# Windowed attention by 32x32 score tiles, causal attention two heads at a time, and weights loaded into the place of used ones

### What is the reference?

```python
x = x + _L0_attn_a_ref(...)      # A: bucket attention and an MLP
x = x + _L0_ffn_ref(...)         # F: local attention and an MLP, twice
x = x + _L0_attn_b_ref(...)      # M: selective scan and eight experts
x = x + _L0_ffn_ref(...)         # F
x = x + _L1_attn_a_ref(...)      # C: windowed attention, 16 heads of 8
x = x + _L1_ffn_ref(...)         # H: sixteen routed experts
x = x + _L1_attn_b_ref(...)      # D: causal attention, 16 heads of 64
x = x + _L1_ffn_ref(...)         # H

def _L1_attn_a_ref(hidden_states, ...):          # H = 16, D = 8, WIN = 32, STRIDE = 128
    gw = jnp.einsum('bghd,bshd->bhgs', q[:, :1], k) * scale      # the first token, all keys
    gctx = jnp.einsum('bhgs,bshd->bghd', jax.nn.softmax(gw, axis=-1), v).reshape(b, 1, e)
    starts = jnp.arange(num_windows) * STRIDE                    # 2 windows per sequence
    widx = starts[:, None] + jnp.arange(WIN)
    aw = jnp.einsum('bwqhd,bwkhd->bwhqk', ql[:, widx], kl[:, widx]) * scale
    ctx = jnp.einsum('bwhqk,bwkhd->bwqhd', jax.nn.softmax(aw, axis=-1), vl[:, widx])
    local = zeros.at[:, flat].add(ctx)
    return jnp.concatenate([gctx, local], axis=1) @ Wo + bo

def _L1_attn_b_ref(x, ...):                      # 16 heads of 64, 256 tokens
    scores = jnp.where(causal, jnp.einsum('bpih,bqih->bipq', q, k) / 8, -100000.0)
    z = jnp.einsum('bpih,biqp->bqih', v, jax.nn.softmax(scores, axis=-1))
    return jnp.einsum('bqih,ihm->bqm', z, W_O) + b_O
```

### Which lines change?

The causal stage gets a function that handles two heads of a pair together and all eight sequences in one pass. The windowed stage gets one with a 32x32 tile for each head and window, and a separate path for the eight first tokens. Their weights, and with them padded copies for the windowed stage (each head's 8 channels in a place of 32), are loaded once the stages before are done with theirs.

```diff
+def causal_attention(net, src, dst, mask, wq, wk, wv, wo, bq, bk, bv, bo):
...
+    SCORES, TURN, MIX = 1, 3, 5
+    turns = units + MIX + 2
...
+                def scores(u):
...
+                    for j in range(2):
+                        out = sc[:, b, j, 0:384].rearrange("p (b n) -> p b n", b=3)[:, 0:3:2, :]
+                        pe.matmul(out, net.ident16[:, :], diagonal, start=True, stop=False,
...
+                    for q, a, z in tiles():
+                        for j in range(2):
+                            half = slice(64 * j, 64 * j + 64)
+                            last = pe.matmul(sc[:, b, j, a:z], qk[half, u % 3, 0, q * P:(q + 1) * P],
+                                             qk[half, u % 3, 1, 0:z - a], start=False, stop=(q == 1),
...
+                def mix(u):
...
+                    for k, a, z, at in ((0, 0, 2 * P, 0), (1, 2 * P, 3 * P, P)):
+                        for j in range(2):
+                            last = pe.matmul(side_ps[64 * j:64 * j + 64, at:at + z - a],
+                                             v_sb[:, r % 2, k, (2 * c + j) * D_DIM:(2 * c + j + 1) * D_DIM],
+                                             turned[:, u % 3, j, a:z], start=(k == 0), stop=(k == 1),
...
+                for t in range(turns):
+                    if t < units:
+                        project(t)
+                    if 0 <= t - MIX < units:
+                        mix(t - MIX)
+                    if 0 <= t - SCORES < units:
+                        scores(t - SCORES)
+                    if closes(t) is not None:
+                        project_out(closes(t))
+                    if t < units:
+                        project_v(t)
+                    if 0 <= t - TURN < units:
+                        turn(t - TURN)
...
+            def _(pool):
+                for u in range(units):
+                    pool.wait_ge(s.sums_turned, u + 1)
+                    for j in range(2):
+                        for q, a, z in tiles():
+                            last = pool.tensor_scalar(probs[:, u % 4, j, a:z], probs[:, u % 4, j, a:z],
+                                                      sums[:, u, j, q:q + 1], 1.0, ALU.mult, ALU.mult)
...
+                def maxima(u):
+                    dve.wait_ge(s.scores_ready, u + 1)
+                    for q, a, z in tiles():
+                        last = dve.tensor_reduce(neg_max[:, u, :, q], sc[:, u % 2, :, a:z], AX, ALU.max, negate=True)
...
+                for t in range(turns):
+                    if t < units:
+                        read_projection(t)
+                    if 0 <= t - MIX < units:
+                        copy_out(t - MIX)
+                    if 0 <= t - SCORES - 1 < units:
+                        turn_sums(t - SCORES - 1)
+                    if 0 <= t - SCORES < units:
+                        maxima(t - SCORES)
+                    if closes(t) is not None:
+                        add_out(closes(t))
+                    if t < units:
+                        read_v(t)
+                    if 0 <= t - TURN < units:
+                        copy_low(t - TURN)
...
+def window_attention(net, src, dst, wq, wk, wv, wo, bq, bk, bv, bo, q_rows, k_rows, o_rows, bq_rows, bk_rows):
...
+    quads, W, wins = 4, 32, 2
+    cols = SEQS * wins * W
...
+                def scores(c):
...
+                    for n in range(SEQS * wins):
+                        for g in range(4):
+                            head, at = slice(W * g, W * g + A_DIM), slice(W * n, W * n + W)
+                            last = pe.matmul(sc[W * g:W * g + W, c % 2, at], q_win[head, c, at], k_win[head, c, at],
...
+                def mix(c):
...
+                    for n in range(SEQS // 2):
+                        for g in range(4):
+                            for r in range(4):
+                                rows = slice(W * r, W * r + W)
+                                head = 4 * c + g
+                                last = pe.matmul(op[W * g:W * g + A_DIM, r, c * P + W * n:c * P + W * n + W],
+                                                 v_win[rows, n, head * A_DIM:(head + 1) * A_DIM],
+                                                 turned[rows, c, n, W * g:W * g + W],
...
+                scores(0)
+                project("kg0", wk, src[:, 0:cols])
+                project("kg1", wk, src[:, cols:2 * cols])
+                project("q_first", wq, firsts(src), SEQS)
+                scores(1)
...
+                for b in range(4):
+                    values(f"v{b}", lambda n, b=b: src[:, (4 * b + n) * P:(4 * b + n + 1) * P])
...
+                for r in range(SEQS):
+                    last = pe.matmul(out[W * (r % 4):W * (r % 4) + W, (r // 4) * LEN:(r // 4 + 1) * LEN],
+                                     q_heads[:, r, :], k_all[:, r * LEN:(r + 1) * LEN], start=True, stop=True,
...
-        net.weights = {g: net.sbuf(f"w_{g}", [P, width[g]]) for g in COLS if g not in "ehq"}
+        net.weights = {g: net.sbuf(f"w_{g}", [P, width[g]]) for g in "kmg"}
+        for one, other in ("ac", "fd", "eh"):
+            net.weights[one] = net.weights[other] = net.sbuf(f"w_{one}{other}", [P, max(width[one], width[other])])
...
+            if st == "A":
+                load_after("c")
...
+            if st == "F" and st not in stages[n + 1:]:
+                load_after("d")
```

More of the change, by code:

```diff
@@ L57 @@
     "g": dict(gate=E2, bias=E2),
-    "c": dict(wq=P, wk=P, wv=P, wo=P, bq=1, bk=1, bv=P, bo=1),
+    "c": dict(wq=P, wk=P, wv=P, wo=P, bq=1, bk=1, bv=P, bo=1, q_rows=512, k_rows=512, o_rows=512, bq_rows=4,
+              bk_rows=4),
     "d": dict(wq=1024, wk=1024, wv=1024, wo=1024, bq=8, bk=8, bv=1024, bo=1),
@@ new lines, in window_attention, with windows, firsts, side @@
+def window_attention(net, src, dst, wq, wk, wv, wo, bq, bk, bv, bo, q_rows, k_rows, o_rows, bq_rows, bk_rows):
+    nc = net.nc
+    quads, W, wins = 4, 32, 2
+    cols = SEQS * wins * W
+    keys = LEN // P
+    scale = A_DIM ** -0.5
+    s = net.signals("window", [
+        "cleared", "cut", "biased", "side_ready", "side_read", "side_taken", "zeroed", "scores_ready", "shifted",
+        "exps_done", "summed", "scaled", "mixed", "out_copied", "first_ready", "first_max", "first_exps", "first_summed",
+        "first_scaled", "first_masked", "steps", "pool_steps"])
+    SIDE = ["q0", "k0", "q1", "k1", "q2", "k2", "q3", "k3", "vw", "kg0", "kg1", "q_first", "kg2", "kg3", "v0", "v1",
+            "v2", "v3", "first", "t0", "t1", "t_first", "t2", "t3", "first_out", "out"]
+    by_act = {"k0", "k1", "k2", "k3", "kg0", "kg1", "kg2", "kg3", "first", "t_first"}
+    place = {name: n for n, name in enumerate(SIDE)}
+    nth = {name: sum((other in by_act) == (name in by_act) for other in SIDE[:n + 1]) for name, n in place.items()}
+    with ExitStack() as ctx:
+        xw = net.sbuf("t_xw", [P, SEQS, wins, W], ctx=ctx)
+        q_win = net.sbuf("t_qwin", [P, quads, cols], ctx=ctx)
+        k_win = net.sbuf("t_kwin", [P, quads, cols], ctx=ctx)
+        v_win = net.sbuf("t_vwin", [P, SEQS // 2, P], ctx=ctx)
+        k_all = net.sbuf("t_kall", [P, TOK], ctx=ctx)
+        v_all = net.sbuf("t_vall", [P, TILES, P], ctx=ctx)
+        q_first = net.sbuf("t_qfirst", [P, SEQS], ctx=ctx)
+        q_heads = net.sbuf("t_qheads", [P, SEQS, W], ctx=ctx)
+        probs = net.sbuf("t_probs", [P, 2, cols], ctx=ctx)
+        turned = net.sbuf("t_turned", [P, quads, SEQS // 2, P], ctx=ctx)
+        neg_max = net.sbuf("t_negmax", [P, quads, SEQS * wins], ctx=ctx)
+        sums = net.sbuf("t_sums", [P, quads, SEQS * wins], ctx=ctx)
+        o_win = net.sbuf("t_owin", [P, quads, SEQS // 2, P], ctx=ctx)
+        f_probs = net.sbuf("t_fprobs", [P, 2, LEN], ctx=ctx)
+        f_max = net.sbuf("t_fmax", [P, 2], ctx=ctx)
+        f_sums = net.sbuf("t_fsums", [P, 2], ctx=ctx)
+        f_turned = net.sbuf("t_fturned", [P, 2, keys, P], ctx=ctx)
+        f_own = net.sbuf("t_fown", [P, SEQS, A_HEADS], ctx=ctx)
+        f_out = net.sbuf("t_fout", [P, SEQS], ctx=ctx)
+        nothing = net.sbuf("t_nothing", [P, P], BF16, ctx=ctx)
+        side_ps = net.psum("t_side", [P, 2, cols], ctx)
+        sc = net.psum("t_sc", [P, 2, cols], ctx)
+        op = net.psum("t_op", [P, 4, cols], ctx)
+        ident = net.w("k", "ident")
+        def windows(t):
+            return t.rearrange("p (s w t) -> p s w t", w=wins, t=P)[:, :, :, 1:1 + W]
+        def firsts(t):
+            return t.rearrange("p (s t) -> p s t", t=LEN)[:, :, 0]
+        def side(name):
+            return side_ps[:, place[name] % 2, :]
+        with nc.Block(no_gpsimd_drain=True) as block:
+            @block.tensor
+            def _(pe):
+                def take(name):
+                    if place[name] >= 2:
+                        old = SIDE[place[name] - 2]
+                        pe.wait_ge(s.side_taken if old in by_act else s.side_read, nth[old])
+                    return side(name)
+                def project(name, w, x, width=cols):
```

(270 more changed lines are left out.)

155 lines of the change are left out of this document (152 added, 3 removed).

### What does the profiler show before the change?

One profiled execution on the slowest core, in us unless ns is written; L12 is line 12 of the kernel. 1 busy time (PEld: TensorE's weight loads), 2 busy tenths in 40 slices (PEclk: granted clock), 3 DMA queues, 4 the chain that ended last, 5 costly groups with the idle time before them and its releaser, 6 DMA issues. The chain is left out here.

```text
span 3287.3 us, 47270 instructions
## 1 busy us (share of the span) xinstructions
PE 2805.7 (85%) x15424; PEld 1924.2 (59%) x15424; DVE 2194.4 (67%) x4230; ACT 1573.3 (48%) x4329; POOL 1365.0 (42%) x1102
## 2 busy tenths in 40 slices
PE   7988798798678777699979879798599899997798
PEld 5987465465333223477736546577377677675677
DVE  5766485575488678577768477566567677675576
ACT  4434665565534333455556556554355422232455
POOL 1221563563153334377746366244177300000576
PEclk8989898899786786899979989998699999998899
DMA  4000000000000000100010000000134000000243
GB/s 203 2 2 1 1 2 1 1 2 1 0 0 0 0 0 0 38 28 26 14 61 2 1 1 2 0 2 0 27 103 126 29 1 1 1 1 1 66 128 103
DMA packets 9977, 80.40 MB, mean 24 GB/s; under 512 B 1640, under 2 KB 1640, under 8 KB 2280
## 3 DMA queue, kind: packets, MB, share of 16 engines
q1 hardware_dynamic: 9744, 77.49, 7.3%
HBM read 76.10 MB, written 1.38 MB: 24 GB/s over the span
## 5 line engine op out<-in xcount | busy, mean ns | idle before, releaser
L346 POOL TENSOR_TENSOR e_hr<-e_hidden,e_hh 128x512 fp32r<-128x512 f32 x392 | 539.7, 1378 | 250.0 <-ACT e_hh L314 249.9
L788 ACT ACTIVATE t_probs<-t_sc,t_negmax 128x128 f32<-128x128 f32 (+3 forms) x640 | 263.8, 416 | 487.8 <-DVE t_negmax L884 486.5
L363 DVE TENSOR_TENSOR e_acted<-e_acted,e_spread 128x512 f32<-128x512 f32 x304 | 257.2, 846 | 165.5 <-ACT e_acted L326 162.8
L326 ACT ACTIVATE e_acted<-e_gate 128x512 f32<-128x512 f32 x328 | 196.2, 598 | 306.9 <-PE e_gate L248 306.7
L340 POOL TENSOR_TENSOR e_wr<-w_experts,e_wh 128x384 fp32r<-128x384 f32 x82 | 84.0, 1025 | 577.7 <-ACT e_wh L308 577.7
L884 DVE TENSOR_REDUCE t_negmax<-t_sc 128x1 f32<-128x128 f32 (+3 forms) x640 | 214.8, 352 | 121.7 <-PE t_sc L684 111.5
L1100 PE MATMUL t_pp<-w_f,G 128*128 128x512 f32 x448 | 249.8, 648 | 41.6 <-ACT G L1178 22.0
L1493 POOL TENSOR_TENSOR m_hc<-m_state,m_c 128x1024 f32<-128x1024 f32 x64 | 158.9, 2485 | 294.1 <-DVE m_state L1556 287.4
L838 POOL TENSOR_TENSOR t_kone<-t_qk,w_k 128x512 f32<-128x512 f32 x128 | 131.9, 1043 | 328.9 <-DVE t_qk L862 191.7
L371 DVE TENSOR_TENSOR e_hidden<-e_acted,e_up 128x512 f32<-128x512 f32 x328 | 225.5, 687 | 61.5 <-PE e_up L248 36.0
L314 ACT ACTIVATE e_hh<-e_hidden 128x512 fp32r<-128x512 f32 x392 | 244.9, 625 | 10.0 <-DVE e_hidden L371 5.2
(11 more groups left out here) (249 smaller groups left out, 6797.9 us busy)
## 6 DMA issues: line engine op xcount, KB each, us to landing
e_spread<-shares_dram SPq DMA_DIRECT2D x24, 1024.0 KB, 4.6
e_spread<-shares_dram SPq DMA_DIRECT2D x8, 896.0 KB, 5.6
w_experts<-w_e_dram SPq DMA_DIRECT2D x1, 6144.0 KB, 37.0
e_spread<-shares_dram SPq DMA_DIRECT2D x8, 768.0 KB, 5.5
e_spread<-shares_dram SPq DMA_DIRECT2D x8, 640.0 KB, 5.6
w_experts<-w_h_dram SPq DMA_DIRECT2D x1, 4800.0 KB, 14.3
e_spread<-shares_dram SPq DMA_DIRECT2D x8, 512.0 KB, 5.9
w_f<-w_f_dram SPq DMA_DIRECT2D x1, 3465.0 KB, 17.3
```

What stands on the lines that cost most here:

```text
L326: act.activation(out[:, n % 2, :], gate_ps[:, n % 2, :], func, **bias).then_inc(done, 1)
L346: pool.tensor_tensor(hid_rest[:, n % 3, :], hidden[:, n % 2, :], hid_high[:, n % 3, :].bitcast(F32), ALU.subtract).then_inc(s.hidden_rest, 1)
L363: dve.tensor_tensor(acted[:, n % 2, :], acted[:, n % 2, :], cut(spread[:, b % 2, :], g), ALU.mult).then_inc(s.weighted, 1)
L788: last = act.activation(probs[0:rows, h % 3, at:at + w], sc[0:rows, h % 2, at:at + w], ACT.Exp, bias=neg_max[0:rows, h, n:n + 1], accum_ou ...
```

### How long did it take before?

| what | us |
|---|---|
| median of 3 runs (lowest, highest) | 3291.02 (3289.93, 3295.18) |
| the profiled execution, and its span | 3289.11, 3287.3 |
| busy over the span: TensorE, DVE, ACT, POOL | 2805.7, 2194.4, 1573.3, 1365.0 |
| windowed stage, first projection to last add | 2145.0 to 2304.0 |
| causal stage, first projection to last add | 2595.7 to 3007.0 |
| causal, TensorE, start to start: mask of 384 columns, 6 mix records, 2 turns of the output, V by 512, projections by 256 (4 records) | 0.26, 0.62, 0.22, 0.86, 0.87 |
| causal, DVE, one instruction: read q, read k, maxima of 128 and of 256, copy of 384 turned, copy of 256 | 0.483, 0.475, 0.291, 0.414, 0.547, 0.424 |
| causal, ACT: exponents of 128 and of 256, and the read of each sum | 0.367, 0.464, 0.196 |

### What was predicted before the run?

TensorE was taken to set the pace in both attentions, with DVE nearly as full in the changed causal stage. Savings of 102 us (causal) and 67 us (windowed) gave 3291 - 102 - 67 = 3122 us, range 3070 to 3190.

### Faster or slower?

New time over old: 0.9335, so faster.

| | us |
|---|---|
| before, median (lowest, highest) | 3292.12 (3289.93, 3295.18) |
| after, median (lowest, highest) | 3074.36 (3070.77, 3080.57) |
| ratio, 95% interval | 0.9335, 0.9319 to 0.9351 |
| span of the profiled execution, before and after | 3287.3, 3074.2 |

What follows compares the result with a forecast made beforehand.

Steps and rivals of the forecast that it cites:

- TensorE sets the pace in both stages: Both attentions: TensorE is busy 410.4 of 426 us (causal) and 154.5 of 178 us (windowed); DVE waits for it.
- Heads on opposite halves of the array overlap: Causal stage: two heads' scores on opposite row halves take 0.85 instead of 1.7 us, mixes on column halves 0.7 instead of 1.24.
- The causal stage saves 102 us: Causal stage: a pair falls from about 6.2 to 4.7 us; 64 pairs with fill and drain make 313 us, from about 415.
- that case: Causal stage, if halves don't overlap: a pair costs 5.8 us, the stage saves only 35 us, and the kernel takes 3189 us.
- The windowed stage's small products take 53 to 63 us: Windowed stage: 512 tiny matmuls of two records each, at 52 to 62 ns a record, take 53 to 63 us.
- The forecast's strongest way to a slower kernel: No overlap and 130 ns or more per tiny record: windowed stage 172 us, causal pair 6.4, kernel about 3298 us; slower: 0.03.
- The rest of the windowed stage takes 39 us: Windowed stage: projections, all tokens' keys and values, first tokens and turns about 31 us; start, tail and handovers 8 us.
- Nothing waits for weights: Both attention stages: weights arrive long before use, so nothing waits there.

### Why was the prediction right, and where it missed?

The main cause of the 218 us: products that use only part of TensorE's array now run at the same time on different parts, and there is less work per head. With the overlap of the causal stage's score and mix products and of the windowed stage's small products taken away, and everything else as changed, the kernel took 3180.3 us against 3074.4 us with it and 3292.1 us before. So overlap gives about 106 us and the rest of the change about 112 us. The stages divide this unequally. Of the 107.7 us saved in the causal stage 82.0 are overlap. Of the 102.2 us saved in the windowed stage only 26.1 are; the other 76.1 us were saved even with the small products on one tile in turn. Before, each head and sequence there cost a round of 0.87 us on TensorE, mostly for scores against all 256 keys, 128 times; after, all score and mix products together take 10.4 us, and 33.3 us without overlap.

**TensorE sets the pace in both stages: right.** In the causal stage it was busy 410.4 of 426 us before and 300.3 of 314 us after. When each pair of heads got 0.65 us more of score time, a pair went from 4.13 to 4.78 us, by just that much. DVE, at about two thirds busy, waits for it. In the windowed stage TensorE was busy 154.5 of 178 us before and 49.7 of the 57.1 us after; with 23 us more of small products the stage took 26 us more.

**Heads on opposite halves of the array overlap: right.** With both heads' scores on one row half their eight records took 1.51 instead of 0.86 us and the kernel 41 us more. With both mixes on one column half their eight took 1.45 instead of 0.80 us, and the stage 40.8 us more. The Trainium skill, in "TensorE: Matmul & The Clock Gate", section "Part 3: Packing small matmuls — row/col tiling", says that products in different row groups run concurrently, and the table in its section "Why this matters for your kernels" says the same of column groups; both traces agree, with 1.51 to 0.86 and 1.45 to 0.80 us.

**The causal stage saves 102 us: right, at 107.7 us, in part because errors cancelled.** The forecast added a pair's steps up to 4.35 us, took 4.7 us because DVE with 3.9 us of work would be nearly as full, and came to 313 us with fill and drain. The last adds of the first and the eighth sequence lie 253 us apart, so seven times eight pairs take 4.52 us each, and the stage takes 304.1 us. The sum of steps was 0.17 us too low: the projections took 0.96 instead of 0.87 us, V 0.54 instead of 0.43 and the mixes 0.80 instead of 0.7, while the six transposes took 0.65 instead of 0.76. DVE did not bind: it was busy 209.0 us for 64 pairs, 3.3 us each, and waited 0.67 and 0.32 us for TensorE in each pair. Without overlap a pair, its share of the output included, took 5.75 us, where the forecast had 5.8 for that case, and the stage 386.1 us. So less work (masks of 256 instead of 384 columns for a head, no turn of the output, one pass of eight sequences instead of two of four) is worth 25.7 of the 107.7 us. One pass alone was not tried; the traces show that in the kernel before the last add of the first half and the first projection of the second lie some 5 us apart, with a drain before and a fill behind.

**The windowed stage's small products take 53 to 63 us: wrong, they take 10.4 us.** This is the step that failed. It priced 1024 records at 52 to 62 ns each, from records in the local attention that are 64 or 128 columns long and share the array two at a time (the 62 ns is a row's length with its tail; from start to start those records took 51 and 58 ns). It scaled the price neither to 32 columns nor to more tiles at once. A record on a 32x32 tile with 32 columns takes 9.5 ns. There are two reasons, both shown. Short records are cheaper by themselves: with the products issued so that up to 16 in a row use the same tile, a score record took 30.2 ns at full clock. And several tiles work at once: that order cost 29 us (26 us by the stage's length, part of it the lower clock) and, at full clock, three times the time of a record. The Trainium skill, in "TensorE: Matmul & The Clock Gate", section "Wait — 56ns, not 53.3ns?", has about 25 ns as the least distance between small products. The 30.2 ns on one tile lie above that; the 9.5 ns with neighbouring products on different tiles are far below it, and there the measurement decides. Nor do the 30.2 ns show such a floor here: 32 columns at the 0.11 us of a record of 128 would make 27 ns (an estimate), and at half the clock another such group took 6.40 us, 50 ns a record. The forecast's strongest way to a slower kernel needed 130 ns or more for each of these records, and no order tried here came near that.

**The rest of the windowed stage takes 39 us: too low, it takes 46.7 us.** The forecast named no lower clock. The granted clock was 0.77 at the stage's start, where the 16 records of the projections took 10.57 us, and 0.60 in its last 17 us, where 32 records for the first tokens took 7.2 and the output's eight 5.1 us. The eight records of 512 columns that open the norm behind the stage took 3.67 us with the full clock granted, so the 24 of the projections and the output would have taken about 11 instead of 15.7 us (an estimate). So the stage took 57.1 us where 95 were forecast, and saved 102 instead of 67 us.

**Nothing waits for weights: right.** Neither stage's first projection shows a wait for a transfer; the windowed one's was released by DVE's copy of the windows. With the causal stage as before but its weights in their new place, that stage took 411.2 us against 411.8 us.

The two stages differ from the forecast by 6 and 35 us, together 41 of the 49 us between 218 and 169. The stretches around them give 3.4 us more, and the medians lie 4.7 us further apart than the profiled spans.

### What carries over to other kernels?

Where a product fills only part of TensorE's rows or columns, put neighbours in the instruction stream on different parts of the array: the same score products cost 9.5 or 30.2 ns each by their order alone. Price a small tile from rows of its own size and of its own neighbours. Where there are none, scale the nearest row by the columns and by the tiles that can work at once, and take that as the lower end of the range: 0.11 us for 128 columns makes 27 ns for 32 on one tile and 7 ns on four, where 30.2 and 9.5 were measured. Before crediting overlap, count the columns that the old kernel computed for nothing: in the windowed stage the mask and the scores against all keys took 0.55 us in each of 128 rounds, some 70 of its 159 us (an estimate). After such a change a stage is bound by its few large products and its handovers, and those are paid at whatever clock is granted.

### What did the runs show of the hardware that was not expected?

- A float32 record of a 32x32 tile with 32 columns takes 9.5 ns (128 in 1.21 us) in the scores, where neighbours differ in rows and columns. In the mixes, where four neighbours share their columns and differ only in rows, a group of 128 is 1.24 us long at full clock, against 1.29 us for the scores.
- With neighbours on different tiles half the clock costs such a group little: the mixes' group is 1.24 us long with 1.00 of the clock granted (at 2177.9 us) and 1.38 us with 0.50 (at 2181.9 and 2195.0 us). On one tile in turn a group of scores is 3.93 us long at full clock and 6.47 us at half, and four projections of 512 columns 1.98 and 3.78 us.
- TensorE, with the products on one tile in turn, was granted 0.65 of its clock from 2161.1 to 2175.6 us though never idle there, where the faster order had 1.00 until 2177 us. Why the clock fell with the order was not tried and stays open.
- Taking away the overlap of eight records (four of 256 and four of 128 columns) costs 0.65 us on rows as on columns. Full serial streaming at the 0.22 and 0.11 us of a record would make 1.32 us (an estimate); they took 1.51 and 1.45 us, and why they take more was not tried.
